# Decoder on one core: routed expert results of 18 of 32 expert pairs go through DRAM and indirect transfers, not through a scatter matmul

**Profile.** The page is one execution under the profiler, slowest core; times in us unless marked ns, Lnnn a source line. Parts: engine busy times, 40 slices in busy tenths (PEclk is TensorE's granted clock), DMA queues, the critical chain, the costliest instruction groups (busy, mean ns, idle before and its releaser), DMA issues.

```text
span 466.8 us, 10226 instructions
## 1 busy us (share of the span) xinstructions
PE 435.8 (93%) x3558; PEld 312.8 (67%) x3558; DVE 271.5 (58%) x911; ACT 264.3 (57%) x673; POOL 111.9 (24%) x158
## 2 busy tenths in 40 slices
PE   4899998999999999999989899999998999999994
PEld 3666665565666666557979576765664478988983
DVE  1457654776655627876475636485647944555543
ACT  2268875675575737564253667688873454444441
POOL 4000011858678755650130100110000000000000
PEclk9779999999999999999999899999999999999998
DMA  8920000100001030000000000000000004334320
GB/s 270 341 113 2 1 1 18 34 19 25 28 18 34 18 111 1 1 0 2 1 0 1 2 2 3 2 1 2 1 2 1 1 23 118 107 101 116 109 76 22
DMA packets 15227, 20.23 MB, mean 43 GB/s; under 512 B 2163, under 2 KB 14027, under 8 KB 14931
## 3 DMA queue, kind: packets, MB, share of 16 engines
q1 hardware_dynamic: 14147, 19.18, 13.3%
q10 hardware_dynamic: 1040, 0.52, 0.4%
HBM read 19.43 MB, written 0.26 MB: 42 GB/s over the span
## 4 chain that ended last, share of the span: by engine, by line
PE 76%; DVE 7%; ACT 6%; POOL 5%; issue 3%; DMA 1%; POOLq 0%; SPq 0%; DVEq 0%; ACTq 0%
PE ps L1181 7%; PE ps L619 6%; PE ps L607 6%; PE ps L642 5%; PE ps L783 5%; PE ps L771 5%; PE ps L756 5%; POOL region L527 4%; PE ps L1165 4%; PE ps L922 3%; PE ps L1140 3%; PE ps L1159 3%; PE ps L911 3%; PE ps L744 3%; PE ps L1175 2%
## 5 line engine op out<-in xcount | busy, mean ns | idle before, releaser
L527 POOL TENSOR_SCALAR region<-region,XI 128x512 f32<-128x512 f32 x48 | 75.9, 1593 | 36.9 <-DVE XI L1620 36.8
L497 POOL TENSOR_TENSOR rstd<-ve,mhalf 128x2 f32<-128x2 f32 (+1 forms) x17 | 13.0, 764 | 294.0 <-DVE ve L1474 294.0
L1610 DVE CUSTOM_DVE_ANT_0 region<-ps,negpad,SN 128x512 f32<-128x512 f32 x64 | 46.3, 748 | 20.6 <-PE ps L756 20.5
L1205 ACT ACTIVATE region<-region,NM 128x128 f32<-128x128 f32 (+1 forms) x128 | 47.7, 450 | 7.0 <-DVE NM L1509 4.0
L1215 ACT COPY region<-ps 128x384 f32<-128x384 f32 (+1 forms) x96 | 38.1, 452 | 19.6 <-PE ps L619 19.4
L1280 ACT ACTIVATE region<-region,XM 128x513 f32<-128x513 f32 x64 | 45.8, 720 | 0.6 <-DVE XM L1610 0.6
L1444 ACT COPY e0w<-ps 128x512 f32<-128x512 f32 x32 | 18.8, 586 | 38.2 <-PE ps L1159 38.2
L619 PE MATMUL ps<-cs,region 128*128 128x128 f32 x256 | 40.1, 291 | 0.3 <-ACT region L1215 0.2
L771 PEld LDWEIGHTS ps<-cs,region 128*128 128x128 f32 x256 | 28.6, 141 | 16.9 <-POOL region L527 7.8
L619 PEld LDWEIGHTS ps<-cs,region 128*128 128x128 f32 x256 | 28.3, 145 | 13.8 <-issue 8.6
L771 PE MATMUL ps<-cs,region 128*128 128x128 f32 x256 | 33.8, 275 | 3.7 <-POOL region L527 1.8
(11 more groups left out here) (235 smaller groups left out, 808.6 us busy)
## 6 DMA issues: line engine op xcount, KB each, us to landing
w13r<-in_w_e SPq DMA_DIRECT2D x32, 176.0 KB
x0ring<-in_w_x SPq DMA_DIRECT2D x16, 192.0 KB
w2r<-in_w_e SPq DMA_DIRECT2D x32, 88.0 KB
e0w<-in_w_e SPq DMA_DIRECT2D x1, 2048.0 KB
hs<-in_halfs SPq DMA_DIRECT2D x1, 1024.0 KB
C<-in_ctx ACTq DMA_DIRECT2D x1, 512.0 KB, 4.5
region<-in_wq_t_x SPq DMA_DIRECT2D x1, 512.0 KB, 5.6
wo_all<-in_wo_x SPq DMA_DIRECT2D x1, 512.0 KB, 6.4
```

The source lines that it names most:

```text
L527: last = nc.gpsimd.tensor_scalar(SR[:, v % HR, q, 0:S2], SR[:, v % HR, q, 0:S2], XI[:, v % HR, q:q + 1], None, ALU.mult)
L1205: last = nc.scalar.activation(probs, ps[:, 2 * (g % 2) + k, cols] if stage == A1 else probs, ACT.Exp, bias=NM[:, g % RING_A, 2 * k + q:2 * ...
L1610: last = nc.vector.tensor_tensor_reduce(out=SR[:, v % HR, q, 0:S2], in0=ps[:, 2 * k + q, :], in1=negpad[:, b, :], scale=1.0, scalar=SN[:, ...
```

**Old kernel.**

- time, median of 3 executions: 466.01 us (465.95 to 468.96)
- profiled execution: 468.66 us, span 466.8 us
- busy PE / DVE / ACT / POOL: 435.8 / 271.5 / 264.3 / 111.9 us
- share of the chain that ended last: PE / DVE / ACT / POOL: 76 / 7 / 6 / 5%
- expert pairs: from 379.7 us to 460.0 us of the span
- TensorE clock granted in the pairs: 1.00

**Task.**

```python
scores = softmax(xf @ gate_w.T); _, idx = top_k(scores + gate_b, 6)
weights = take_along_axis(scores, idx, axis=1)
# pos: place of a token in its expert's queue; entries with pos >= 64 are dropped
xb = zeros((64, 64, 128)).at[se, pos].set(xf[tok], mode='drop')
h  = silu(einsum('ecd,eid->eci', xb, w1)) * einsum('ecd,eid->eci', xb, w3)
yb = einsum('eci,edi->ecd', h, w2)
y  = zeros_like(xf).at[tok].add(yb[se, min(pos, 63)] * (weights * (pos < 64)))
z  = silu(xf @ ws1.T) * (xf @ ws3.T) @ ws2.T
x  = layernorm(x + y + z)
```

**Modification.** The first 18 pairs (36 experts) lose the PW product, the transposes and the scatter. Their output rows are copied from PSUM to SBUF and stored to a DRAM tensor of 2304 rows, one DMA from ScalarE for every two pairs. VectorE ranks each token's chosen experts among those 36 and builds for each token 6 row numbers and 6 weights, between the gating products of those pairs; an absent entry (not chosen, or dropped by capacity) gets a number out of bounds. When all 9 stores have landed, GpSimd issues 24 indirect DMAs (4 tiles x 6 entries, one row of 512 bytes for each of 128 tokens) that skip numbers out of bounds into a zeroed buffer. VectorE adds each fetched tile, times its weight, to the residual: 18 of these blends lie between the gating products of pairs 24 to 31, six after them. The last 14 pairs work as before. The pair loop is unrolled, the hidden buffers grow from 2 to 4 for the first 18 pairs, and the weight ring grows from 4 to 8 slots up to pair 21.

```diff
...
-C_ALL = C_LT + E0 * E0
+C_ROW = C_LT + E0 * E0
+FETCHED = 18
+FETCH_E = 2 * FETCHED
+ROWS_KEPT = FETCH_E * CAP
+C_ALL = C_ROW + FETCH_E
...
+        HIDDEN = 4
+        GG = sb("GG", [F1, HIDDEN, 2 * CAP])
+        HG = sb("HG", [F1, HIDDEN, 2 * CAP])
         PW = sb("PW", [P, 2, NT, 2 * CAP])
         YS = sb("YS", [P, 2, P])
...
+        row_i = sb("row_i", [P, NT * K1], mybir.dt.uint32)
+        w_k = sb("w_k", [P, NT * K1])
+        FETCH = part_of(VM[:].rearrange("p a b c d -> p (a b c d)"), 0, j=NT * K1, d=P)
...
+        def kept_rows(t, n=1):
+            if t < 8:
+                return CNT[:, t * P:(t + n) * P]
+            if t < 16:
+                return region2[:, 4096 + (t - 8) * P:4096 + (t - 8 + n) * P]
+            return VMf[:, (NT * K1 + t - 16) * P:(NT * K1 + t - 16 + n) * P]
+
+        def w13_in(t):
+            s = t % WEIGHTS
+            return w13r[:, s] if s < RING else part_of(OCf, 4 * F1 * (s - RING), k=4, f=F1)
+
+        def w2_in(t):
+            s = t % WEIGHTS
+            return w2r[:, s] if s < RING else part_of(WOf[0:F1, :], 2 * P * (s - RING), k=2, d=P)
...
+        def weights_full(t):
+            return (X0_FULL if t % WEIGHTS < 4 else 0) + 32 * (t // WEIGHTS + 1)
+
+        def hidden_bank(t):
+            return t % HIDDEN if t < FETCHED else 2 + t % 2
...
-            for r in range(RING):
-                sp.wait_ge(ring_full[r], X0_FULL)
-                sp.dma_start(w13r[:, r], w13_e1[r]).then_inc(ring_full[r], 16)
-                sp.dma_start(w2r[:, r], w2_e1[r]).then_inc(ring_full[r], 16)
-            with sp.Fori(1, PAIRS // RING) as i:
-                for r in range(RING):
-                    sp.wait_ge(e1.y, RING * i + r - RING + 1)
-                    sp.dma_start(w13r[:, r], w13_e1[ds(RING * i + r, 1)].rearrange("a p k d -> (a p) k d")
-                                 ).then_inc(ring_full[r], 16)
-                    sp.dma_start(w2r[:, r], w2_e1[ds(RING * i + r, 1)].rearrange("a p k d -> (a p) k d")
-                                 ).then_inc(ring_full[r], 16)
+            for t in range(PAIRS):
+                if t < RING:
+                    sp.wait_ge(ring_full[t], X0_FULL)
+                elif t < WEIGHTS:
+                    sp.wait_ge(x0.out, 2)
+                else:
+                    sp.wait_ge(e1.y, t - (WEIGHTS if t < FETCHED + RING else RING) + 1)
+                sp.dma_start(w13_in(t), w13_e1[t]).then_inc(ring_full[t % WEIGHTS], 16)
+                sp.dma_start(w2_in(t), w2_e1[t]).then_inc(ring_full[t % WEIGHTS], 16)
...
+            nc.gpsimd.memset(FETCH, 0.0).then_inc(e1.cleared, 1)
             root(nm.X1_0)
             root(nm.X1_1)
+
+            pool.wait_ge(e1.listed, 1)
+            pool.wait_ge(e1.cleared, 1)
+            pool.wait_ge(e1.rows, 16 * (FETCHED // 2))
+            for tile in range(NT):
+                for i in range(K1):
+                    j = K1 * tile + i
+                    nc.gpsimd.indirect_dma_start(FETCH[:, j, :], None, expert_rows[:, :],
+                                                 bass.IndirectOffsetOnAxis(row_i[:, j:j + 1], 0),
+                                                 bounds_check=ROWS_KEPT - 1, oob_is_err=False
+                                                 ).then_inc(e1.fetched[tile], 16)
...
-            def pair(t, r):
-
-
-                p = r % 2
-                if not known(t) or t < PAIRS:
-                    pe.wait_ge(e1.pw, t + 1)
-                    if not known(t) or t >= 2:
-                        pe.wait_ge(e1.pm, t - 1)
-                    for k in range(NT):
-                        last = nc.tensor.transpose(ps[:, p, k * P:(k + 1) * P], PW[:, p, k, :], ident)
-                    last.then_inc(e1.pw_t, 1)
-                    if not known(t) or t >= 2:
-                        pe.wait_ge(e1.hg, t - 1)
-                    pe.wait_ge(ring_full[r], X0_FULL + (((t - r) * (32 // RING) + 32) if not known(t) else 32 * (t // RING + 1)))
-                    for k in range(4):
-                        last = nc.tensor.matmul(ps[0:F1, 2 + p, k * CAP:(k + 1) * CAP], w13r[:, r, 2 * (k % 2) + k // 2, :],
-                                                XBT[:, ds(2 * t + k % 2, 1), :].rearrange("p e s -> p (e s)"),
-                                                start=True, stop=True)
-                    last.then_inc(e1.hidden, 1)
-                if not known(t) or 1 <= t < PAIRS + 1:
-                    q, rr = 1 - p, (r - 1) % RING
-                    pe.wait_ge(e1.hg, t)
-                    if not known(t) or t >= 3:
-                        pe.wait_ge(e1.ys, t - 2)
-                    for k in range(2):
-                        last = nc.tensor.matmul(ps[k * CAP:(k + 1) * CAP, 4 + q, 0:P], HG[:, q, k * CAP:(k + 1) * CAP],
-                                                w2r[:, rr, k, :], start=True, stop=True)
-                    last.then_inc(e1.y, 1)
-                if not known(t) or t >= 2:
+            def turn_weights(t):
+                p = t % 2
+                pe.wait_ge(e1.pw, t - FETCHED + 1)
+                if t >= FETCHED + 2:
+                    pe.wait_ge(e1.pm, t - FETCHED - 1)
+                else:
+                    pe.wait_ge(e1.hg, t - 3)
+                for i in range(NT):
+                    last = nc.tensor.transpose(ps[:, p, i * P:(i + 1) * P], PW[:, p, i, :], ident)
+                last.then_inc(e1.pw_t, 1)
+
+            def expert_hidden(t):
+                if t >= FETCHED:
+                    pe.wait_ge(e1.hg, t - 1)
+                elif t >= HIDDEN:
+                    pe.wait_ge(e1.hg, t - HIDDEN + 1)
+                pe.wait_ge(ring_full[t % WEIGHTS], weights_full(t))
+                for i in range(4):
+                    last = nc.tensor.matmul(ps[0:F1, hidden_bank(t), i * CAP:(i + 1) * CAP],
+                                            w13_in(t)[:, 2 * (i % 2) + i // 2, :], XBT[:, 2 * t + i % 2, :],
+                                            start=True, stop=True)
+                last.then_inc(e1.hidden, 1)
+
+            def expert_rows_out(t):
+                pe.wait_ge(e1.hg, t + 1)
+                if t >= 2:
                     pe.wait_ge(e1.ys, t - 1)
-                    for k in range(NT):
-                        last = nc.tensor.matmul(ps[:, O_BANK, k * P:(k + 1) * P], PM[:, (r - 2) % RING, k * P:(k + 1) * P], YS[:, p, :],
-                                                start=False, stop=False, skip_group_check=True)
-                    last.then_inc(e1.added, 1)
-
-            run_pairs(pe, pair)
+                for i in range(2):
+                    last = nc.tensor.matmul(ps[i * CAP:(i + 1) * CAP, 4 + t % 2, 0:P], HG[:, t % HIDDEN, i * CAP:(i + 1) * CAP],
+                                            w2_in(t)[:, i, :], start=True, stop=True)
+                last.then_inc(e1.y, 1)
+
+            def scatter(t):
+                pe.wait_ge(e1.ys, t + 1)
+                for i in range(NT):
+                    last = nc.tensor.matmul(ps[:, O_BANK, i * P:(i + 1) * P], PM[:, t % RING, i * P:(i + 1) * P],
+                                            YS[:, t % 2, :], start=False, stop=False, skip_group_check=True)
+                last.then_inc(e1.added, 1)
+
+            for t in range(FETCHED):
+                expert_hidden(t)
+                if t >= 2:
+                    expert_rows_out(t - 2)
+            for t in range(FETCHED, PAIRS + 2):
+                if t < PAIRS:
+                    turn_weights(t)
+                    expert_hidden(t)
+                if t == FETCHED:
+                    expert_rows_out(t - 2)
+                if t <= PAIRS:
+                    expert_rows_out(t - 1)
+                if t >= FETCHED + 2:
+                    scatter(t - 2)
...
+            def rows_kept(t):
+                act.wait_ge(e1.y, t + 1)
+                nc.scalar.copy(kept_rows(t), ps[:, 4 + t % 2, 0:P]).then_inc(e1.ys, 1)
+                if t % 2:
+                    act.wait_ge(e1.ys, t + 1)
+                    act.dma_start(expert_rows[(t - 1) * P:(t + 1) * P, :].rearrange("(a p) d -> p a d", p=P),
+                                  kept_rows(t - 1, 2).rearrange("p (a d) -> p a d", a=2)).then_inc(e1.rows, 16)
+
+            def rows_out(t):
+                act.wait_ge(e1.y, t + 1)
+                if t >= FETCHED + 2:
+                    act.wait_ge(e1.added, t - FETCHED - 1)
+                nc.scalar.copy(YS[:, t % 2, :], ps[:, 4 + t % 2, 0:P]).then_inc(e1.ys, 1)
+
+            for t in range(FETCHED):
+                expert_silu(t)
+                if t >= 2:
+                    rows_kept(t - 2)
+            for t in range(FETCHED, PAIRS + 1):
+                if t < PAIRS:
+                    turned_weights(t)
+                    expert_silu(t)
+                if t == FETCHED:
+                    rows_kept(t - 2)
+                    rows_kept(t - 1)
+                else:
+                    rows_out(t - 1)
...
+            def ranks():
```

(159 more changed lines are left out.)

**Predicted.** The prediction took TensorE to bound the kernel where the change acts: 466 us, less 25 us from 18 shorter pairs, plus 3 us (of 0 to 7) for the indirect transfers, gave 444 us, between 438 and 456 us.

**Outcome.** Change in run time: -3.2%.

| | before | after |
|---|---|---|
| time, median of 4 executions | 467.49 us (465.95 to 469.74) | 453.71 us (451.11 to 458.21) |
| ratio to before | | 0.968, 95% interval 0.961 to 0.976 |
| profiled execution, span | 468.66 us, 466.8 us | 451.11 us, 449.3 us |
| from the first pair's first matmul to the sum with the residual | 80.3 us | 61.4 us |
| of that, up to the end of PE's last scatter | 80.3 us | 55.4 us |

What follows compares the result with a forecast made beforehand.

Steps and rivals of the forecast that it cites:

- The gain on TensorE: First 18 pairs of the expert stage: without scatter and transposes, 20 us instead of 45, a gain of 25 us.
- What sets the 1.1 us of these pairs: First 18 pairs: PE needs 0.97 us, weights and stored rows about 1.2 us, partly absorbed by eight loaded pairs; 1.1 taken.
- a ceiling of 285 GB/s: DMA in the expert stage: a share of 0.35 at 100 GB/s was taken to mean at most about 285 GB/s.
- The 24 indirect transfers as a new end: GpSimd, from some 22 us into the stage: 1.2 to 1.5 us each, slipping the end by 0 to 7 us.
- the 3 us it took: End of the expert stage: slip from the indirect transfers, chosen as 3 us out of 0 to 7 us.
- The way to a slower kernel that the prediction named: Transfers of 2.4 us or more need 58 us, VectorE waits before its gating, total about 470 us; chance of slower 0.06.

**Why the prediction was right, and where its number was off.**

The prediction said 444 us, between 438 and 456 us. Measured were 453.71 us against 467.49 us, ratio 0.968 (0.961 to 0.976): faster as forecast, inside the range, but near its upper end.

- **The gain on TensorE: right.** It said that 18 pairs without transposes and scatter go from 2.5 to about 1.1 us and the stage gains 25 us. The pairs took 1.14 us, and PE's work of the stage 55.4 us instead of 80.3 us, a gain of 24.9 us. This is the main cause of the measured outcome.
- **What sets the 1.1 us of these pairs: wrong, and the number right by luck.** It gave PE 0.97 us a pair and took 1.1 us because the weights and stored rows (together 336 KB a pair) seemed to need that long at a ceiling of 285 GB/s. The pairs took 1.14 us from the start, where the DMA engines' share was 0.13, and also later at 0.99 and 297 GB/s, without a gap on PE. So the ceiling was about right and the loads never held PE up; the 1.14 us are PE's own. The 0.97 us had been read from the chain of waits, which gives the overlap of two groups of matmuls to the one before: from start to start hidden and output matmuls took 0.69 and 0.37 us in the kernel before, and without transposes and scatter between them 0.77 and 0.37 us.
- **The 24 indirect transfers as a new end: right in kind, and in the range, but over the 3 us it took.** It said that they would start some 22 us into the stage, take 1.2 to 1.5 us each, and slip the end by 0 to 7 us. The last stored rows landed 23.5 us into it, and the first transfer began at 24.5 us. A transfer takes 1.30 us from start to start at least and 1.41 on average; the last is issued 1.6 us after PE's end, lands 2.1 us later, and six blends of 0.39 us follow. Together the sum comes 6.1 us after PE's last scatter. With only 12 of the 24 transfers it comes 0.3 us after it, and the kernel takes 446.3 us instead of 451.5 us.
- **A term that was missing: the clearing of the fetch buffer, 4.7 to 4.9 us.** The prediction looked only at the expert stage. The change also puts a memset of 128x3072 on GpSimd into the last attention, some 69 us ahead of the pairs. While it runs (2.66 us), a VectorE TENSOR_SCALAR of 128x4 takes 2.16 us instead of 0.23 us; ScalarE and then TensorE wait 1.7 us for it. With that one line moved into the expert stage the kernel took 448.6 us instead of 453.5 us; added alone to the kernel before it cost 4.7 us (470.8 against 466.1 us). How the 4.7 to 4.9 us come about is only in part shown. The same gap of 1.7 us stands on TensorE in all nine profiled executions with the memset there, and in three of them the granted clock then fell from 1.00 to 0.50 for some microseconds. The way between the two normalizations around the memset took 28.4 us without it, 30.0 us with it, and 32.7 to 34.3 us where the clock fell. That is 1.6 us lost in six executions and 4.3 to 5.9 us in three, 2.6 us on average; where the other 2 us of the medians are lost, and why the clock fell in just these three, stays open.

The sum with these terms is 467.5 - 24.9 + 6.1 + 4.9 = 453.6 us. That it meets the median to 0.1 us is luck: the kernel before took 465.4 to 466.1 us on the other chips, the changed kernel's stage 61.3 to 63.5 us, and the 4.9 us are from another chip. Both missing pieces, 3.1 us of the transfers and 4.9 us of the memset, went the same way, and the range held because it reached 12 us up. The way to a slower kernel that the prediction named (2.4 us or more a transfer) did not come: the averages of the kernels with all 24 were 1.41 to 1.50 us. But its mechanism, VectorE standing at a fetched tile in front of work that TensorE waits for, was seen in one repetition of the changed kernel, for 2.1 us.

The Trainium skill, in "SBUF — State Buffer", section "Who interferes with whom", says that a tensor_scalar of VectorE can run in a mode that takes the port pair it shares with GpSimd, and that whichever instruction is issued first then holds the pair to its end. By that rule the small operation waits for the rest of the memset. No trace shows the mode or the port, but the times agree: begun 0.53 us after the memset, it ended about when the memset did, while the operations reading PSUM beside it kept their 0.42 us. The same section says that an operation with two SBUF inputs contends only with a GpSimd instruction that reads SBUF, and in the moved place such operations indeed kept their time beside the memset.

What stays open: why four to eight of the 24 transfers take 0.2 to 1.2 us more than the others, and why a few land after 4.2 to 4.4 us and not 2.1 (from the first start to the last it was 32.4 to 34.5 us; with the memset moved, and in the changed kernel on the same chip, the 12th transfer landed late, and TensorE waited 2.1 us, because VectorE stood at the second fetched tile). Changing the number of fetched pairs did not settle the best split: 16 pairs took 453.4 us and 14 took 454.9 us beside 451.5 us with 18, but they also moved the blends; with 16 pairs and later blends the stage took 61.2 us, where 18 had 61.3 to 63.5 us. The memset and a changed split were not tried together.

**What to carry to other kernels.**

Take work off the bounding engine, then ask at once what the freed time ends on: here a serial chain on an idle engine (24 transfers x 1.30 us, landing and blends) gave back a quarter of the gain. Look also for the small instructions of a change that lie elsewhere: a 2.7 us memset on an idle GpSimd cost 4.7 to 4.9 us. A VectorE operation on the path stood behind it (at least 1.6 us in every profile), and in three of nine profiles TensorE's clock fell behind the gap. Also, a price read from a chain of waits can hold the overlap with a neighbour: before moving work away, read the groups from start to start. And if an in-order engine waits for data in the middle of its work, put that wait behind everything that others need from it.

**What the runs showed of the hardware.**

- An indirect transfer of 128 rows from DRAM costs GpSimd 1.00 us plus 0.30 us of issue. The last one of the changed kernel, with no weights loading beside it, landed 2.1 us after its start. VectorE's waits for the first three tiles ended 2.1 to 3.4 us after the start of the tile's last transfer, and in three profiles a transfer that others waited for took 4.2 to 4.4 us. The Trainium skill, in "DMA: Bandwidth & Descriptors", section "Anatomy of one DMA — SWDGE (gpsimd) path", gives about 2.0 us plus the bytes' time for a transfer issued from GpSimd. The 2.1 us agree, the longer ones do not.
- A VectorE TENSOR_SCALAR of four elements per partition can take 2.16 us beside a GpSimd memset (nine profiles of nine), while custom operations from PSUM (128x256) beside it keep 0.42 us.
- A store of 128 KB from ScalarE's queue landed after 3.6 to 4.0 us (medians of four, changed kernel) while weights streamed at a DMA share of 0.89 to 0.99, and after 1.8 us in a pause at a share of 0.28. In both kernels with 16 fetched pairs the last store, begun in the same pause, took 3.4 us; why is open.
